# One token order for each core, own exponentials kept in SBUF, and one 128x128 map in place of three projections

## What was changed

Each core gets its tokens in an order of its own: tokens behind the own ones first (descending), then those ahead of them, and the own 512 last. For a pair of sets of which one is later than the own tokens the roles of query and key are swapped by the choice of the map, so all pairs are one triangle in this order, and the own queries' columns are part of it. They make the first eight chunks (NA), whose exponentials go to SBUF and are used again for the values; each chunk was taken with its own maximum, and a weight for each token set puts that right, applied to the normalised tokens (ztok) on GpSimd. The other ten chunks stay in PSUM.

No q, k or v is made. With z = normalised token + 1, scores are z M z, where M is made from the modulated Wq and Wk; keyed is M (or its transpose, or a mix for two sets) times z. The values are z summed with the exponentials, and one product with a value map behind that. There is a new order of loads and statistics, square roots by Ln and Exp on ScalarE, and matmuls whose results nobody reads at the start (unread). Chunks 6 and later go round two pairs of PSUM banks; seven folds lie between the chunks and five behind them. The separate load of own tokens (256 KB) and the mask of the own scores (1216 KB) are gone.

```diff
--- before.py
+++ after.py
...
-PIECES, _c = [], 0
-for _s in range(NT):
+REST = T - OWN
+SETS = range(NT)
+OWN_SETS = range(REST // P, NT)
+MIXED = (REST // P - 1, REST // P + 1)
...
+    return max(0, P * s - REST)
+CHUNKS = []
+for _i in range(NT // 2):
+    _n0 = OWN - first_own(2 * _i)
+    CHUNKS.append([(0, 2 * _i, REST + first_own(2 * _i), _n0),
+                   (_n0, 2 * _i + 1, REST + first_own(2 * _i + 1), OWN - first_own(2 * _i + 1))])
+NA = len(CHUNKS)
+_c = 0
+for _s in range(REST // P):
     _q = P * _s
-    while _q < T:
-        _n = min(BANK - _c % BANK, T - _q)
-        PIECES.append((_c, _s, _q, _n))
+    while _q < REST:
+        _n = min(BANK - _c % BANK, REST - _q)
+        if _c % (2 * BANK) == 0:
+            CHUNKS.append([])
+        CHUNKS[-1].append((_c % (2 * BANK), _s, _q, _n))
         _c, _q = _c + _n, _q + _n
-CHUNKS = [[x for x in PIECES if x[0] // (2 * BANK) == i] for i in range(-(-_c // (2 * BANK)))]
+WIDTH = [sum(x[3] for x in pieces) for pieces in CHUNKS]
...
+def token_order(core):
+    g0 = stream_start(core)
+    if g0 < 0:
+        tokens = np.concatenate([np.arange(T - 1, g0 + OWN - 1, -1), np.arange(g0 + OWN)])
+    else:
+        r, whole = g0 % P, g0 // P * P
+        end = g0 + OWN + (P - r) % P
+        tokens = np.concatenate([np.arange(whole), np.arange(T - 1, end - 1, -1), np.arange(whole, g0),
+                                 np.arange(end - 1, g0 + OWN - 1, -1), np.arange(g0, g0 + OWN)])
+    return tokens, tokens >= g0 + OWN
...
+    later = token_order(core)[1].reshape(NT, P).astype(f)
     flag = np.full((P, 1), 1.0 if core else 0.0)
-    return [np.ascontiguousarray(a, f) for a in (np.eye(P), tab, mask, diag, own, flag)]
...
+        zT, keyed, stage0 = buf(T), buf(T), buf(T)
+        xtok = buf(T).rearrange("p (t d) -> p t d", t=NT)
+        stage1 = buf(T)
+        n = len(LSETS) * P
+        lift = stage1[:, 0:n].rearrange("p (t d) -> p t d", t=len(LSETS))
+        mixed, corr = stage1[:, n:n + 2 * P], stage1[:, n + 2 * P:n + 4 * P]
+        diag = buf(P)
+        expd = buf(sum(WIDTH[:NA]))
+        ztok = buf(T).rearrange("p (t d) -> p t d", t=NT)
+        attended, values_map = buf(PARTS[1][1] - PARTS[0][0]), buf(P)
+        wq_s, wk_s, wv_s, centre, modw, qmT, kmT, mTs, dmap = (w1b[:, P * j:P * j + P] for j in range(9))
+        wmod_s = w2b[:, :]
...
+        def pair(i):
+            return i % 3 if i < 6 else i % 2
+        def reused(i):
...
...
-            return Eown[s % 4][:, PARTS[k][0] - PARTS[0][0]:PARTS[k][1] - PARTS[0][0]]
+            o = 2 * BANK * pair(i)
+            return ps[:, o:o + WIDTH[i]]
+        def exps(i):
+            return expd[:, EXPS[i]:EXPS[i] + WIDTH[i]] if i < NA else chunk(i)
...
+            a, b = max(PARTS[k][0], first_own(s)), PARTS[k][1]
+            e = EXPS[s // 2] + (s % 2) * (OWN - first_own(s - 1)) + a - first_own(s)
+            return a - PARTS[0][0], b - PARTS[0][0], expd[:, e:e + b - a]
+        AV_SETS = [[s for s in (*OWN_SETS, *range(REST // P)) if first_own(s) < PARTS[k][1]] for k in range(2)]
         def half_of(bufs, e, h):
...
@@ -462,156 +538,210 @@
                 return nc.tensor.transpose(o, i, ident[0:n, 0:n])
...
+            def unread(k, b=7):
+                for _ in range(k):
+                    mm(bank(b)[:, 0:P], ones, ones, start=True, stop=True)
+            def own_by_channel():
+                pe.wait_ge(s_id, 16)
+                pe.wait_ge(s_x[0], 16)
+                for t in range(OT):
+                    last = tr(b6[:, P * t:P * t + P], xtok[:, 12 + t, :])
+                last.then_inc(t_made, 1)
...
+                for j in range(a, b):
+                    last = mm(o[:, j:j + 1], wmod_s[:, j * P:(j + 1) * P], silu, start=True, stop=True)
...
+            def query_and_key_maps():
+                made(pe, "modulated")
+                pe.wait_ge(s_wl, 64)
+                mm(bank(2)[:, P:2 * P], wq_s, modw, start=True, stop=True).then_inc(t_made, 1)
+                mm(bank(2)[:, 2 * P:3 * P], wk_s, modw, start=True, stop=True).then_inc(t_made, 1)
+            def score_maps():
+                kept_by_act(pe, "key_map")
+                mm(bank(3)[:, 0:P], qmT, kmT, start=True, stop=True)
+                mm(bank(3)[:, P:2 * P], kmT, qmT, start=True, stop=True).then_inc(t_made, 1)
+            def normed(k):
...
                 for t in range(4):
-                    last = tr(bank(j)[:, P * t:P * t + P], xntok[:, 4 * j + t, :])
-                last.then_inc(t_xnT, 1)
...
-            def by_channel(w, j, done):
-                o = unit_bank()
-                pe.wait_ge(a_hT, j + 1)
-                mm(o, w, hT[:, 512 * j:512 * j + 512], start=True, stop=True).then_inc(done, 1)
...
-            def by_token(j):
-                o = unit_bank()
-                for t in range(4):
-                    last = mm(o[:, P * t:P * t + P], hT[:, 512 * j + P * t:512 * j + P * t + P], wv_s,
+                    last = tr(bank(b)[:, P * t:P * t + P], ztok[:, t0 + t, :])
+                last.then_inc(t_zT, 1)
+            def keyed_sets(k, lifted, after):
+                t0, b = ((0, 4), (4, 5), (12, 6), (8, 7))[k]
+                pe.wait_ge(*lifted)
+                pe.wait_ge(a_zT, after)
+                kept_by_act(pe, "score_map")
+                for t in range(t0, t0 + 4):
+                    w = lift[:, LSETS.index(t), :] if t in LSETS else mTs
+                    last = mm(bank(b)[:, P * (t - t0):P * (t - t0) + P], w, zT[:, P * t:P * t + P],
                               start=True, stop=True)
-                last.then_inc(t_v, 1)
...
-            pe.wait_ge(a_x1, 1)
-            pe.wait_ge(v_mod, 1)
-            by_channel(wq_s, 0, t_q)
-            by_channel(wq_s, 1, t_q)
-            by_channel(wk_s, 1, t_k)
-            normed(2)
-            normed(3)
-            by_channel(wq_s, 2, t_q)
-            by_channel(wk_s, 2, t_k)
-            normed(4)
-            for j in (3, 4):
-                by_channel(wq_s, j, t_q)
-                by_channel(wk_s, j, t_k)
-            for j in range(1, 5):
-                by_token(j)
+                last.then_inc(t_key, 1)
+            def mixed_sets():
+                pe.wait_ge(a_key, 4)
+                for j, t in enumerate(MIXED):
+                    last = mm(bank(7)[:, P * j:P * j + P], dmap, zT[:, P * t:P * t + P], start=True, stop=True)
+                last.then_inc(t_made, 1)
+            def value_map():
+                made(pe, "mixed")
+                pe.wait_ge(s_wv, 32)
+                made(pe, "value_bias")
+                mm(bank(7)[:, 2 * P:3 * P], modw, wv_s, start=True, stop=False)
+                mm(bank(7)[:, 2 * P:3 * P], ones[0:1, :], bvr[0:1, :], start=False, stop=True).then_inc(t_made, 1)
...
             def fold(u):
                 l, i = FOLD[u]
+                b = fold_bank(u)
                 if u >= 1:
-                    pe.wait_ge(a_f, u)
+                    pe.wait_ge(a_f, max([0] + [k + 1 for k in range(u) if fold_bank(k) == b]))
...
-            pe.wait_ge(a_qk, 9)
-            pe.wait_ge(a_hT, 5)
...
-            for i, pieces in enumerate(CHUNKS):
-                if i >= 3:
...
+            def scores0(i):
...
-                    pe.wait_ge(v_v, 4)
-                for c0, s, q0, n in pieces:
-                    o = c0 % (6 * BANK)
-                    last = mm(ps[:, o:o + n], kT0[:, P * s:P * s + P], qT0[:, q0:q0 + n],
+                    pe.wait_ge(a_key, 2)
+                else:
+                    pe.wait_ge(a_e, reused(i))
...
+                o = 2 * BANK * pair(i)
+                for c0, s, q0, n in CHUNKS[i]:
+                    last = mm(ps[:, o + c0:o + c0 + n], keyed[:, P * s:P * s + P], zT[:, q0:q0 + n],
                               start=True, stop=True)
                 last.then_inc(t_s, 1)
...
+            def own_values(k, j0, j1):
+                for j in range(j0, min(j1, len(AV_SETS[k]))):
+                    s = AV_SETS[k][j]
+                    a, b, e_ = own_part(k, s)
+                    if k and j == 0:
+                        pe.wait_ge(a_att, 1)
+                    pe.wait_ge(g_z, 1 + (s % 12) // 4 + 1 if s < 12 else 1)
+                    mm(bank(4)[:, a:b], ztok[:, s, :], e_, start=(j == 0), stop=(j == len(AV_SETS[k]) - 1))\
+                        .then_inc(t_av, 1)
+            def values_mapped(k):
+                pe.wait_ge(a_att, k + 1)
+                a, b = PARTS[k][0] - PARTS[0][0], PARTS[k][1] - PARTS[0][0]
+                o = bank(4)[:, 0:b - a] if k else bank(5)[:, 304:304 + b - a]
+                mm(o, values_map, attended[:, a:b], start=True, stop=True).then_inc(t_vx, 1)
+            made(pe, "ones")
+            unread(30)
+            modulation(0, 2, s_wmod, bank(2))
+            own_by_channel()
+            unread(8)
+            query_and_key_maps()
+            unread(2)
+            score_maps()
+            normed(0)
+            normed(1)
+            unread(4)
```

(269 more changed lines are left out.)

464 lines of the change are left out of this document (226 added, 238 removed).

## The computation

```python
mod = (_silu(c) @ wmod).reshape(1, 6, 1, -1)
sa, ca, ga, sb, cb, gb = (mod[:, j] for j in range(6))
ga = (2 * (ga >= 0) - 1) * jnp.maximum(jnp.abs(ga), 0.25)      # gb likewise
h = _layernorm(x, axis=-1) * (1 + ca) + sa

def _L0_attn_ref(x, Wq, bq, Wk, bk, Wv, bv):
    q = x @ Wq + bq
    k = x @ Wk + bk
    v = x @ Wv + bv
    scores = jnp.einsum('btd,bsd->bts', q, k) / 128 ** 0.5
    scores = jnp.where(jnp.tril(ones), scores, -1e30)
    m = jnp.max(scores, axis=(-2, -1), keepdims=True)
    e = jnp.exp(scores - m)
    w = e / jnp.sum(e, axis=(-2, -1), keepdims=True)
    return jnp.einsum('bts,bsd->btd', w, v)

x = x + ga * _L0_attn_ref(h, ...)
h = _layernorm(x, axis=-1) * (1 + cb) + sb
x = x + gb * _L0_ffn_ref(h, ...)       # six layers of local attention and feed-forward
```

## Baseline

| | |
|---|---|
| time, median of 3 runs | 475.02 us (474.28 to 475.49) |
| the profiled execution's own time | 475.23 us |
| its span on the slowest core (core 1) | 473.4 us |
| spans of the eight cores | 465.8 to 473.4 us |
| mean granted TensorE clock, cores | 0.981 to 1.000 |
| core 1 busy: TensorE, VectorE, ScalarE, GpSimd | 433.0, 363.3, 313.6, 218.6 us |

### Profiler output for the unedited kernel

How to read it: one execution, slowest core, us unless ns; L and a number is a source line. 1 busy time by engine, 2 the same in 40 slices (tenths; PEclk the granted TensorE clock), 3 DMA queues, 4 the chain that set the end, 5 groups by cost and what they waited for, 6 DMA issues and landing times.

```text
span 473.4 us, 13031 instructions; the slowest of 8 cores (465.8 to 473.4 us)
## 1 busy us (share of the span) xinstructions
PE 433.0 (91%) x4682; PEld 317.5 (67%) x4682; DVE 363.3 (77%) x947; ACT 313.6 (66%) x582; POOL 218.6 (46%) x217
## 2 busy tenths in 40 slices
PE   2799999977899999798999999999999999999876
PEld 2365657945467777565867867867776786777766
DVE  3936666677778877886989989888887898789734
ACT  1346668454548678565678778776777877876764
POOL 0000001005486484467567567557656657565700
PEclk9999999999889999898999999999999999999999
DMA  6897330000000200000400003000300100000000
GB/s 169 242 277 216 143 140 1 2 0 0 1 3 12 82 11 2 0 11 6 135 1 4 12 23 116 2 9 6 136 1 3 46 2 3 2 2 2 1 3 17
DMA packets 22011, 21.84 MB, mean 46 GB/s; under 512 B 7230, under 2 KB 19132, under 8 KB 21052
## 3 DMA queue, kind: packets, MB, share of 16 engines
q1 hardware_dynamic: 21516, 20.55, 14.4%
q10 hardware_dynamic: 432, 0.46, 0.3%
HBM read 20.80 MB, written 0.20 MB: 44 GB/s over the span
## 4 chain that ended last, share of the span: by engine, by line
PE 52%; issue 18%; DVE 14%; POOL 12%; ACT 3%; DMA 1%; DVEq 0%; POOLq 0%; SPq 0%; ACTq 0%
PE ps L620 10%; PE ps L462 8%; PE ps L552 7%; PE ps L783 5%; PE ps L725 4%; POOL arena L1956 4%; PE ps L761 4%; POOL arena L1977 3%; POOL arena L1969 3%; PE ps L538 3%; PE ps L811 2%; PE ps L577 2%; PE ps L840 2%; PE ps L570 2%; DVE arena L1582 2%
## 5 line engine op out<-in xcount | busy, mean ns | idle before, releaser
L462 PE MATMUL ps<-ident,arena 128*128 128x128 f32 x479 | 78.5, 287 | 23.1 <-DMA ident<-const_eye 8.1
L462 PEld LDWEIGHTS ps<-ident,arena 128*128 128x128 f32 x479 | 56.1, 145 | 44.4 <-issue 8.3
L620 PE MATMUL ps<-wqk,xa 128*128 128x512 f32 (+1 forms) x156 | 78.1, 628 | 1.4 <-ACT xa L1121 1.2
L783 PE MATMUL ps<-arena,wvo 128*128 128x128 f32 (+1 forms) x608 | 74.4, 276 | 1.1 <-ACT arena L1195 1.1
L783 PEld LDWEIGHTS ps<-arena,wvo 128*128 128x128 f32 x608 | 70.9, 192 | 2.6 <-ACT arena L1195 2.2
L1969 POOL TENSOR_TENSOR arena<-arena,small 128x512 f32<-128x512 f32 x34 | 35.5, 1045 | 76.3 <-DVE small L1624 76.3
L1962 POOL TENSOR_TENSOR arena<-arena 128x512 f32<-128x512 f32 x40 | 50.8, 1270 | 35.4 <-DVE arena L1592 35.4
L1986 POOL TENSOR_TENSOR arena<-arena,small 128x512 f32<-128x512 f32 (+1 forms) x38 | 36.3, 956 | 37.0 <-DVE small L1666 36.3
L1956 POOL TENSOR_TENSOR arena<-arena 128x512 f32<-128x512 f32 x34 | 43.2, 1271 | 5.6 <-DVE arena L1582 5.1
L1977 POOL TENSOR_TENSOR arena<-arena,small 128x512 f32<-128x512 f32 x40 | 41.8, 1045 | 6.1 <-DVE small L1624 5.1
L1187 ACT ACTIVATE arena<-ps 128x512 f32<-128x512 f32 (+1 forms) x38 | 21.0, 552 | 31.8 <-PE ps L462 31.8
(11 more groups left out here) (143 smaller groups left out, 864.1 us busy)
## 6 DMA issues: line engine op xcount, KB each, us to landing
wqk<-in_L_ffn_Wqkv SPq DMA_DIRECT2D x6, 1024.0 KB, 6.5
w1b<-in_L_ffn_W SPq DMA_DIRECT2D x6, 341.0 KB, 7.6
arena<-const_own_mask SPq DMA_DIRECT2D x1, 1216.0 KB, 14.5
arena<-in_L_attn_x SPq DMA_DIRECT2D x4, 256.0 KB, 9.0
KT<-values_by_channel SPq DMA_DIRECT2D x2, 512.0 KB, 10.0
KT<-in_L_ffn_Wo SPq DMA_DIRECT2D x2, 512.0 KB, 10.6
arena<-values_by_channel SPq DMA_DIRECT2D x2, 512.0 KB, 7.2
arena<-in_L_ffn_Wo SPq DMA_DIRECT2D x2, 512.0 KB, 10.8
```

The source lines that it names most:

```text
L462: return nc.tensor.transpose(o, i, ident[0:n, 0:n])
L620: return mm(o, tokens_in(e, 0)[:, c:], wqk[:, w:w + 512], start=True, stop=True)
L783: last = mm(op[:, c:].rearrange("p (w q) -> p w q", q=W), wvo[:, o:o + P], of_head(j), start=(h == FIRST_OUT and j == 0), stop=(h != FIRST ...
```

## Expected

The prediction took TensorE to set the pace ahead of the layers, with nothing edited behind the first projection. Its terms, 14 - 3.5 + 12 = 22.5 us gained, nearly all passed on, gave about 453 us, range 446 to 461.

## Measured

The edit saved 2.5% of the run time.

The kernel takes 463.84 us (median of 4 runs, 462.46 to 464.79) against 475.25 us for the one before (4 runs, 474.28 to 477.17). The ratio is 0.9753, with a 95% interval of 0.9713 to 0.9792. That is 11.4 us faster where 22 us were forecast, and above the predicted range of 446 to 461 us.

A forecast was written before the change was run, and what follows sets the result against it.

The forecast's parts named there:

- score stretch: First to last score matmul: 43.5 us growing to 47 us with folds, first part of the values and waits, 3.5 us lost.
- behind the first projection: From the first layer projection on: nothing is edited, so nearly all of the 22.5 us gained ahead is passed on.
- my 30.4 us: Score stretch: the scores alone, 43.5 us less 13.1 us of twelve folds, with the same number of columns afterwards.
- my values term: Score stretch: the first part of the values adds some 6.5 us, nearly half of 14.8 us.
- the waits term: Score stretch: about 2.5 us of waits, since only two PSUM pairs remain in turn.
- the strongest way to a slower kernel: Chunks wait for exponentials, some 1.5 us over 16; first layer tile loses to waits and lower clock: 477 us; slower 0.03.
- Prologue: Start to first score: small products, 16 narrow key matmuls and two token groups; first score near 19 us, 14 us gained.
- Tail: Last score to first projection, 23.2 us: second score pass gone, a chain of about 11 us stays, 12 us gained.
- the likeliest case: Whole kernel: about 453 us from the three terms ahead of the layers; chance of faster 0.95.

## Looking back

### Why the prediction was right in its direction and wrong by half

What was right: a gain clear of noise, its place (ahead of the first layer), and that it passes on to the end. The first projection of the layers starts 10.0 us earlier in the mean of the cores, and the span is 11.7 us shorter.

**The main cause of the gain is the second score pass.** The kernel before with this pass alone left out (its matmuls, masks and exponentials) took 466.25 us against 474.36 us, 8.1 us less (interval 6.8 to 9.9 us). The whole change gives 11.4 us. The rest is the net of the other changes: the first score came 8.7 us earlier, and the stretch from there to the last score grew by 9.5 us.

The forecast was a sum of three terms: 14 us from an earlier first score, 3.5 us lost in the score stretch, 12 us gained between the last score and the first projection. Means of the eight cores:

| term | forecast | measured |
|---|---|---|
| start to first score | -14 us | -8.7 us (32.2 to 23.6) |
| first to last score | +3.5 us | +9.5 us (43.6 to 53.1) |
| last score to first projection | -12 us | -10.8 us (23.6 to 12.8) |
| behind the first projection | 0 | -1.7 us |

**Score stretch, 6.0 us short: the largest miss, and the step that failed.** The forecast for this stretch was 47 us: 30.4 us of scores, 7.6 us for seven folds (products of later layers' weights), some 6.5 us for the first part of the values, and 2.5 us of waits. It left out that making keys had moved into this stretch. On core 4 of the kernel after, where a matmul's time counts up to the start of the next, the 53.2 us are 32.8 us of scores, 7.6 us of folds, 4.7 us of values, 6.3 us of other products (3.1 us of keys, 1.2 us of transposes and 2.0 us of corrections and maps), and 1.7 us idle. The 6.3 us stood in no term of the stretch. The forecast counted all sixteen key products, with two of the four groups of token transposes, ahead of the first chunk. The diff has twelve of the key products, the transposes of the other two token groups, the corrections and the value map between the first chunks. So the 8.7 us that the first score gained were paid back before the last score: the scores end at 76.7 us, and ended at 75.8 us before. The scores were 2.4 us over my 30.4 us, my values term was 1.8 us and the waits term 0.8 us too large, and the sum closes: 47 + 6.3 + 2.4 - 1.8 - 0.8 = 53.1 us. What the forecast named as the strongest way to a slower kernel, that two PSUM pairs in turn would make each chunk wait for its exponentials, did not come true: on core 4 no score record waited for them.

Of the 2.4 us of the scores 1.7 us are the clock: the first eight score records took 5.40 us, at a granted clock of 0.62. The same eight took 3.70 us with 28 more matmuls that nobody reads in TensorE's gaps, and the stretch was then 51.5 us.

**Prologue, 5.3 us short.** The forecast added a few short products to the landing of the tokens at 8 us and put the first score near 19 us. They are a chain through four engines that takes 12.6 us from the modulation product to the first score (11.7 to 24.4 us on core 4), and that product starts late. Single edits showed two things in it, and the trace a third:
- On core 4 ScalarE issued nine loads before its table load, until 9.5 us, so the first exponential came at 10.8 us and VectorE's statistics, which stand behind it, at 11.5 us. With six of the loads issued by SyncE the exponential came 4.0 us earlier in the mean of the cores, but the first score only 1.0 us: TensorE was at its first 30 unread matmuls until 9.5 to 10.9 us. So this wait was mostly hidden under another.
- VectorE's four lifts (operations that make the key maps of single token sets) took 3.8 us beside GpSimd's and 1.1 us with GpSimd's put behind them. The first score then came 1.5 us earlier. The Trainium skill, in SBUF — State Buffer, section "SBUF: two separate sides", says that a VectorE operation with two SBUF inputs and a GpSimd operation that reads SBUF lock each other out for a whole instruction. The trace agrees: a 128x128 operation took 0.35 us alone and up to 1.42 us beside GpSimd's 1.1 to 1.3 us ones.
- On four of the eight cores the first map product (Wq with the modulation) waited up to 1.0 us for the landing of a bias of 0.5 KB, which on core 4 took 8.9 us from its issue. With the small loads issued by SyncE no core waited for it.

**Tail, 1.2 us short.** From the last score to the first projection, with the chain of maximum, sum, residual and normalisation, it took 12.8 us, against 23.6 us before, where the forecast had 12 us less. Leaving out the second pass alone took 7.2 us from it. The other 3.6 us fit the first part of the values, 4.7 us of products that now run in the score stretch; that is argued, and no run moved them alone.

**The clock was named only in the way to a slower kernel.** It belonged in the likeliest case. All cores and runs together had a granted clock of 0.987 before and 0.974 after, and 0.980 in the kernel before without its second pass. On core 4 of the kernel after the lower level (1.2 GHz) came at about 25 us and from 97 to 113 us, each time behind microseconds in which TensorE was busy for about half of the time (2.2 of 4 us, 1.8 of 4 us). That alone does not bring it: core 1 of the kernel before was busy for 2.4 of 5 us from 95 us on and stayed at the upper level. With 28 matmuls put into the gaps the clock was 0.990 and the time 460.10 us, so about 4 us of the missing gain. The second stretch at half clock cost little until the third group of projections: 16.9 us from the first projection to it, and 15.6 us with the gaps filled.

With the six loads, the lifts and the additional matmuls changed at once the kernel took 457.33 us, 4.3 us above the forecast. Its milestones are still further off: the first score 3.3 us short of its term, the stretch 4.4 us (51.5 against 43.6 us before, where 3.5 us more were forecast), the tail 1.2 us. About 3 us of these 8.9 us came back behind the first projection (367.9 against 370.9 us), which the forecast had put at nothing. (These are means of the cores in one execution, and the time is that of the slowest core.) That the key and map work left out of the stretch is what its 4.4 us are made of is argued from the sum above; no run moved that work.

### What to carry to other kernels

A milestone that comes earlier is not a gain while work slides past it: add up all of TensorE's work from the start to the last milestone before the unchanged part, and check that every new product in the diff stands in one term. In a startup chain, read what each engine's queue holds ahead of the first instruction that counts (loads to issue, filler matmuls, a neighbour's use of SBUF), and expect that removing one of them shows the next. Where a change takes work from TensorE, put a lower clock for the following microseconds into the likeliest case: here the mean granted clock fell from 0.987 to 0.974, and filling the gaps gave back about 4 us.

### What the runs showed of the hardware

- VectorE's scalar_tensor_tensor on 128x128 with two SBUF tensors took 0.35 us alone and 1.13 us in the median while GpSimd ran, on all eight cores. On core 4 one VectorE operation got through for each GpSimd operation.
- A load issue on ScalarE took 0.38 to 2.22 us on core 4. Nine in a row ended at 7.5 to 9.5 us, depending on the core, and held its table load and first exponential back until then. The Trainium skill, in Trainium Kernel Development and Optimization, section "Key Constraints", says that issuing from several engines only saves issue time. The trace agrees that it saves it: with six of the loads issued by SyncE, ScalarE's issues ended at 2.8 us on every core, and the first exponential came 4.0 us earlier in the mean. The kernel gained little by it, as another wait stood beside it.
- The granted clock can read 1.00 while TensorE runs at about half rate, ahead of the first change on record. Without the unread matmuls, core 3 read 1.00 in every window up to 95 us, among them

```profile
24.00:28.00 4.00, 3.37 (x4) 1.51 (x5) 1.97 (x9) 2.63 (x7) 0.00 (x0) 1.00 0.97 289
```

  where the eight score records from 24.64 us took 6.62 us, against 3.70 us for the same eight at the upper level with 28 more matmuls. So early in an execution the duration of a known matmul tells the clock, and the row may not.
